# Shared feed-forward blocks in another order on TensorE, with two buffers for the block's rows

## The diff under test

In the twelve blocks the groups of the first product and the second product become functions of their own. The transposes of the next block stand between this block's third and fourth group, and the next block's first group between this block's fourth group and its second product. `xh` and `xl` get room for two blocks. ScalarE and VectorE make the next block's halves before the gelu and the gate of the fourth group, and no longer after it. The first group waits for `xl` as a whole; before, its terms on `xh` could run ahead of that wait. The second product goes row tile by row tile (`i` outside, `j` inside). The experts' order is not changed.

```diff
-    keep["xh"], keep["xl"] = (sb(n, [P, DT, NB], FP16) for n in ("xh", "xl"))
+    keep["xh"], keep["xl"] = (sb(n, [P, 2 * DT, NB], FP16) for n in ("xh", "xl"))
...
+    def halves_of(stage, m, name):
+        return keep[name][:, bass.ds((m & 1) * DT, DT) if stage is shared else slice(0, DT), :].rearrange("p t n -> p (t n)")
...
-        def shared_block(m, u, more=None, between=None):
-            ffn(shared, m, s1, s2, more or (shared, m + 1, 1 - u), between=between)
-
+        def shared_pair(m, u, j, between=None):
+            if j == 0:
+                shared.until(pe, "xl", of(shared, "xl", m, 1))
+            shared.until(pe, "act", of(shared, "act", m, j + 1 - shared.banks))
+            rows = slice(u * DT, (u + 1) * DT)
+            high, low = (keep[n][:, rows, :] for n in ("xh", "xl"))
+            for half in range(2):
+                lo = (half * SH_PAIRS + j) * P
+                for dt in range(DT):
+                    for i, (a, x) in enumerate([(s1[0], high), (s1[0], low), (s1[1], high)]):
+                        mm = nc.tensor.matmul(psH[j][:, half * NB:(half + 1) * NB], a[:, dt, lo:lo + P], x[:, dt, :],
+                                              start=(dt == 0 and i == 0), stop=(dt == DT - 1 and i == 2))
+            mm.then_inc(shared.sem["h_mm"], 1)
...
+        def shared_output(m, between=None):
+            shared.until(pe, "y_ready", of(shared, "y_ready", m))
+            for i in range(NBT):
+                for j in range(SH_PAIRS):
+                    if i == 0:
+                        shared.until(pe, "actl", of(shared, "actl", m, j + 1))
...
+                mm.then_inc(shared.sem["y_mm"], 1)
+
+        def shared_block(m, u, last=False, between=None):
+            shared_pair(m, u, 1, between)
+            shared_pair(m, u, 2, between)
+            if not last:
+                row_transposes(shared, m + 1, 1 - u)
+            shared_pair(m, u, 3, between)
+            if last:
+                row_transposes(expert, 0)
+            else:
+                shared_pair(m + 1, 1 - u, 0)
+            shared_output(m, between)
+
+        shared_pair(0, 0, 0)
         for m in range(2):
             shared_block(m, m)
...
     # ScalarE
+            ahead = more and stage is shared and more[0] is shared
             for j in range(n):
+                if ahead and j == n - 1:
+                    row_high(*more)
...
-            if more:
+            if more and not ahead:
                 row_high(*more)
...
     # VectorE
+            ahead = more and stage is shared and more[0] is shared
             for j in range(n):
-
+                if ahead and j == n - 1:
+                    row_low(*more)
...
-            if more:
+            if more and not ahead:
                 row_low(*more)
```

More of the change, by code:

```diff
@@ L1626, in __init__ @@
         self.sem, self.done, self.rows_done = sem, done, done + (1 if done else 0)
-        self.xh, self.xl = keep["xh"], keep["xl"]
+        self.xh, self.xl = (keep[n][:, 0:DT, :] for n in ("xh", "xl"))
         self.gel, self.actf = (sb(n, [P, 2, NB], FP32) for n in ("gel", "actf"))
@@ L1684, in row_high @@
         act.wait_ge(self.sem["x_mm"], m + self.rows_done + 1)
-        self.nc.scalar.activation(self.xh[:].rearrange("p t n -> p (t n)"), self.psX[:], ACT.Copy).then_inc(self.sem["xh"], 1)
+        self.nc.scalar.activation(self.xh.rearrange("p t n -> p (t n)"), self.psX[:], ACT.Copy).then_inc(self.sem["xh"], 1)
     def gelu(self, act, m, j):
@@ L1703, in row_low @@
         dve.wait_ge(self.sem["xh"], m + self.rows_done + 1)
-        self.nc.vector.tensor_tensor(self.xl[:].rearrange("p t n -> p (t n)"), self.psX[:],
-                                     self.xh[:].rearrange("p t n -> p (t n)"), ALU.subtract).then_inc(self.sem["xl"], 1)
+        self.nc.vector.tensor_tensor(self.xl.rearrange("p t n -> p (t n)"), self.psX[:],
+                                     self.xh.rearrange("p t n -> p (t n)"), ALU.subtract).then_inc(self.sem["xl"], 1)
     def gate(self, dve, m, j):
@@ L1938, in feed_forward @@
     xrow = sb("xrow", [P, 2, NBT, D], FP32)
-    xh, xl = keep["xh"], keep["xl"]
+    xh, xl = (keep[n][:, 0:DT, :] for n in ("xh", "xl"))
     gel = sb("gel", [P, 2, NB], FP32)
@@ L2348, in ffn @@
                     between()
-        def shared_block(m, u, more=None, between=None):
-            ffn(shared, m, s1, s2, more or (shared, m + 1, 1 - u), between=between)
+        def shared_pair(m, u, j, between=None):
[11 more added lines that the diff above has]
+            mm.then_inc(shared.sem["h_mm"], 1)
+            if between:
+                between()
+        def shared_output(m, between=None):
[4 more added lines that the diff above has]
+                        shared.until(pe, "actl", of(shared, "actl", m, j + 1))
+                    for s, (a, x) in enumerate([(acth, s2[0]), (acth, s2[1]), (actl, s2[0])]):
+                        mm = nc.tensor.matmul(psY[i][:, 0:D], a[:, j, i * P:(i + 1) * P], x[:, j, :],
+                                              start=(j == 0 and s == 0), stop=(j == SH_PAIRS - 1 and s == 2))
+                    if between:
+                        between()
+                mm.then_inc(shared.sem["y_mm"], 1)
[11 more added lines that the diff above has]
+        shared_pair(0, 0, 0)
         for m in range(2):
@@ L2381, in _ @@
         pe.wait_ge(table_ready, 1)
-        shared_block(NSH - 1, 1, (expert, 0), next_place)
+        next_place()
+        shared_block(NSH - 1, 1, True, next_place)
         def weights_ready(e, u, last):
@@ L2395, in row_high @@
             stage.until(act, "xT_mm", of(stage, "xT_mm", m, 1))
-            nc.scalar.activation(xh[:].rearrange("p t n -> p (t n)"), psX[:], ACT.Copy).then_inc(stage.sem["xh"], 1)
+            nc.scalar.activation(halves_of(stage, m, "xh"), psX[:], ACT.Copy).then_inc(stage.sem["xh"], 1)
         def ffn(stage, m, gate_bias, more, beside=None, rows=NB):
@@ L2551, in row_low @@
             stage.until(dve, "xh", of(stage, "xh", m, 1))
-            nc.vector.tensor_tensor(xl[:].rearrange("p t n -> p (t n)"), psX[:], xh[:].rearrange("p t n -> p (t n)"),
-                                    ALU.subtract).then_inc(stage.sem["xl"], 1)
+            nc.vector.tensor_tensor(halves_of(stage, m, "xl"), psX[:], halves_of(stage, m, "xh"), ALU.subtract).then_inc(stage.sem["xl"], 1)
         def ffn(stage, m, bias, more, result, beside=None, rows=NB):
```

## What the kernel has to compute

```python
x = x + _L0_xattn_ref(_layernorm(x), ctx, ctx, mask, Wq, bq, Wk, bk, Wv, bv, Wo, bo, 16)
x = x + _L0_ffn_ref(_layernorm(x), Ws1, bs1, Ws2, bs2, We1, be1, We2, be2, Wr, br)
...
def _geglu(h):
    a, g = jnp.split(h, 2, axis=-1)
    return a * jax.nn.gelu(g, approximate=False)
xf = x.reshape(-1, Dm)                        # 4096 rows of 256
ys = _geglu(xf @ Ws1 + bs1) @ Ws2 + bs2       # the shared part: 256 -> 2 x 512 -> 256
...                                           # router: the top 2 of 12 experts, weights w
h = jnp.einsum('nd,edh->enh', xf, We1) + be1[:, None, :]
yE = jnp.einsum('enh,ehd->end', _geglu(h), We2) + be2[:, None, :]
return (ys + jnp.einsum('end,ne->nd', yE, w)).reshape(B, T, Dm)
```

## The kernel as it stood

| What | Value |
|---|---|
| time, median of 3 runs | 1055.14 us (1048.85 to 1058.56) |
| profiled execution, its time | 1045.75 us |
| profiled execution, its span | 1044.0 us |
| TensorE matmul, busy | 939.9 us (90% of the span) |
| VectorE, busy | 713.3 us (68%) |
| ScalarE, busy | 568.2 us (54%) |
| gelu in the twelve blocks, mean of 48 | 473 ns |
| gate in the twelve blocks, mean of 48 | 482 ns |
| copy to `acth`, mean of 48 | 411 ns |
| subtraction to `actl`, mean of 48 | 420 ns |
| weight piece copied to high on ScalarE, mean of 12 | 513 ns |

### Its profile

How to read it: one execution, slowest core, us unless ns; L and a number is a source line. 1 busy time by engine, 2 the same in 40 slices (tenths; PEclk the granted TensorE clock), 3 DMA queues, 4 the chain that set the end, 5 groups by cost and what they waited for, 6 DMA issues and landing times.

```text
span 1044.0 us, 26850 instructions
## 1 busy us (share of the span) xinstructions
PE 939.9 (90%) x7515; PEld 691.4 (66%) x7515; DVE 713.3 (68%) x1842; ACT 568.2 (54%) x1276; POOL 375.3 (36%) x537
## 2 busy tenths in 40 slices
PE   5578999999998787979999899999799999999996
PEld 4223445445454344857887698888588888888885
DVE  5676778888877725646886666777457667667753
ACT  2126565565655565324543665767346666666653
POOL 5310212445445263132420443445223443433342
PEclk9879999999999999989999999999999999999998
DMA  4553324263552042137654553555214544535232
GB/s 148 139 107 73 104 73 105 82 183 98 132 152 85 24 159 66 62 127 273 218 196 131 152 135 48 140 134 143 41 34 132 143 91 98 138 49 142 44 54 42
DMA packets 107927, 117.34 MB, mean 112 GB/s; under 512 B 20396, under 2 KB 99960, under 8 KB 107648
## 3 DMA queue, kind: packets, MB, share of 16 engines
q1 hardware_dynamic: 87168, 67.97, 23.5%
q0 software_dynamic: 20064, 47.20, 18.1%
q10 hardware_dynamic: 560, 0.53, 0.1%
HBM read 73.91 MB, written 38.87 MB: 108 GB/s over the span
## 4 chain that ended last, share of the span: by engine, by line
PE 42%; DMA 5%; issue 4%; DVE 2%; ACT 1%; DVEq 1%; SPq 0%; POOL 0%; ACTq 0%; POOLq 0%
PE ff_psH L2316 25%; PE ff_psY L2343 14%; DMA ff_xrow<-expert_in 2%; PE ff_psX L2270 2%; PE ff_psH L2285 2%; DVE ff_actf L2569 1%; DMA ff_xrow<-xn 1%; PE ff_psY L2300 1%; DMA ff_x<-out_dram 1%; DMA expert_in<-ff_zeros 1%; DVE ff_actl L2562 1%; ACT ff_gel L2410 0%; DMA out_dram<-ff_x 0%; POOL out_dram L2251 0%; SPq L1982 0%
## 5 line engine op out<-in xcount | busy, mean ns | idle before, releaser
L2316 PE MATMUL ff_psH<-xh,ff_wx 128*128 128x256 f16 (+1 forms) x1776 | 270.6, 264 | 14.5 <-issue 10.4
L2316 PE MATMUL ff_psH<-xl,ff_wx 128*128 128x256 f16 (+1 forms) x888 | 218.1, 264 | 0.0
L1126 DVE TENSOR_REDUCE fast_negm<-fast_psS 128x2 f32<-128x512 f32 x256 | 168.2, 685 | 68.4 <-PE fast_psS L514 67.3
L886 ACT ACTIVATE fast_PT<-fast_psT 128x512 f32<-128x512 f32 x256 | 147.1, 596 | 104.3 <-PE fast_psT L546 104.2
L2251 POOL DMA_INDIRECT out_dram<-ff_ysc,ff_trow x78 | 124.4, 1595 | 200.1 <-ACT ff_ysc L2458 184.6
L2316 PEld LDWEIGHTS ff_psH<-xh,ff_wx 128*128 128x128 f16 x1776 | 167.4, 99 | 36.6 <-issue 14.8
L2569 DVE SCALAR_TENSOR_TENSOR ff_actf<-ff_psH,ff_b1T,ff_gel 128x256 f32<-128x256 f32 (+1 forms) x234 | 105.5, 453 | 102.6 <-ACT ff_gel L2410 100.8
L2410 ACT ACTIVATE ff_gel<-ff_psH,ff_b1T 128x256 f32<-128x256 f32 (+1 forms) x234 | 104.6, 450 | 81.5 <-PE ff_psH L2316 66.7
L2343 PE MATMUL ff_psY<-ff_wx,ff_acth 128*128 128x256 f16 x792 | 132.4, 273 | 0.9 <-DVE ff_actl L2562 0.7
L514 PE MATMUL fast_psS<-fast_Kz,fast_Qs 128*128 128x512 f16 x256 | 100.5, 397 | 32.4 <-DVE fast_negm L1126 23.6
L2405 ACT ACTIVATE ff_acth<-ff_actf 128x256 f16<-128x256 f32 (+1 forms) x282 | 110.5, 392 | 32.8 <-DVE ff_actf L2569 31.2
(11 more groups left out here) (276 smaller groups left out, 1678.7 us busy)
## 6 DMA issues: line engine op xcount, KB each, us to landing
ff_st<-in_L_ffn_We_dram POOLq DMA_DIRECT2D x12, 1536.0 KB, 8.5
ff_xrow<-expert_in SPq DMA_DIRECT2D x41, 256.0 KB
ff_st<-in_L_ffn_We_dram POOLq DMA_DIRECT2D x12, 768.0 KB, 10.0
fast_Qs<-qstk SPq DMA_DIRECT2D x48, 128.0 KB
fast_xbuf<-in_x_dram SPq DMA_DIRECT2D x8, 512.0 KB, 5.2
fast_words<-in_mask_BxSxS_bk_dram SPq DMA_DIRECT2D x8, 512.0 KB
fast_xres<-in_x_dram SPq DMA_DIRECT2D x8, 512.0 KB, 4.0
out_dram<-fast_x1s SPq DMA_DIRECT2D x8, 512.0 KB, 5.2
```

The lines of the kernel that those rows point to most:

```text
L886: nc.scalar.activation(PT[:, n % NPT, :], psT[n % 2][:], ACT.Exp).then_inc(sem["exp_done"], 1)
L1126: nc.vector.tensor_reduce(negm[:, two(b), t, 2 * p:2 * p + 2], src, AX.X, ALU.max, negate=True).then_inc(sem["max_done"], 1)
L2316: mm = nc.tensor.matmul(psH[j % stage.banks][:, (half + 1) * NB - rows:(half + 1) * NB], a[:, dt, lo:lo + P], x[:, dt, NB - rows:], start= ...
```

## Expected

The prediction took TensorE to set the shared stage's pace, with the low half missing a new deadline. Added waits per block plus 1.3 us for each of two transfers summed to about +9 to +10 us: 1064 us, range 1055 to 1071.

## On the chip

Run time went up by 1.1%.

The changed kernel takes 1064.27 us (median of 6 runs, 1058.73 to 1068.0) against 1052.68 us for the kernel before on the same chip: 11.6 us more, a ratio of 1.0112 with a 95% interval of 1.0081 to 1.0143 (8.5 to 15 us). The profiled execution took 1064.55 us and its span is 1062.8 us.

What follows compares the result with a forecast made beforehand.

Steps and rivals of the forecast that it cites:

- TensorE sets the pace and the change has little to remove: Shared stage: TensorE nearly never idles; removable waits before the second product are 1.3 us in block 2, 0.5 in three comparison blocks.
- The copy and the subtraction take 1.27 us, against 1.31 that there are: Low half's way after the transposes: ScalarE copy 0.58 us plus VectorE subtraction 0.69, against one TensorE group of 1.31.
- Waits by kind of block: Low half comes 4.9 us after a second product (plain), 5.4 (pieces), 5.8 (comparisons); TensorE wants it at 4.5.
- plain block: Block without pieces or comparisons ahead of the subtraction: about +0.5 us against the period before, counted for one block.
- block with comparisons: Block where VectorE computes an expert comparison of 1.75 us ahead of the subtraction: +0.95 us in each of three.
- block with pieces: Block with expert weight pieces, 0.56 us on VectorE and 0.51 on ScalarE, ahead of the halves: +1.0 in each of three.
- Block 2: Block 2 of the shared stage: +1.2 us against its period before.
- Two transfers fix times: Rows transposed at 480.29 come no earlier, with a group now behind them (+1.3); experts' first rows follow block 9's later result (+1.3).
- The sum: Block terms and both transfers over the shared stage: about +9 to +10 us, giving 1064 us.
- The larger chance, 0.53: Whole kernel's time within 1% of before: 0.53; slower by over 1% had 0.43, faster by over 1% 0.04.

## Looking back

### Why the prediction was right, and where it missed

The main cause of the 11.6 us is that the next block's first group now stands ahead of the second product and needs the low half 1.31 us after the transposes, while it arrives 0.4 to 2.6 us later than that. In the trace TensorE waits 13.8 us for it in 11 blocks, where it waited for none. With the group behind the second product again the waits for the low half are gone, and the kernel is 5.8 us over the kernel before and not 11.6. Edits that aim at the lateness alone bring the 11.6 us down as follows: four matmuls on the high half ahead of the wait, waits of 7.4 us and a loss of 7.7; transposes and halves one group earlier, 5.4 and 7.1; expert work behind the fourth group, 10.1 and 6.0; all three together, 3.3 and 6.9. The first two are not clear of the scatter by themselves. So a third to a half of the loss is shown to be this lateness and what hangs on it, and the loss does not follow the waits one to one.

- **TensorE sets the pace and the change has little to remove.** Right. The gain was put at 1.3 us in block 2 and 0.5 in each of three blocks; 1.5 and 1.6 in all are what those waits had cost.
- **The copy and the subtraction take 1.27 us, against 1.31 that there are.** The durations were right (0.61 and 0.70), but the way between them was left out. Two buffers make the address depend on the block, and register instructions behind the wait put 0.35 us ahead of the copy and 0.31 ahead of the subtraction: 1.97 us, in block 1 with nothing else on the way. In blocks 3 and 10 of the same kernel, where the subtraction's address is fixed, it starts 0.04 us after the copy and TensorE waits 0.43 and 0.42 us and not 0.72. With the loops written out, so that all addresses are fixed, the waits of 0.72 fell to 0.40 to 0.49; the time did not fall.
- **Waits by kind of block.** A plain block was put at 0.5 us more, and block 3 is 0.6; the wait of block 1 (0.9 with what it costs beyond the idle time) was not counted. The period of a block with comparisons was put at 0.95 us more and is 1.05 more (9.93 against 8.88). A block with pieces was put at 1.0, and two are 1.26 more (9.61 against 8.35); the third, block 4, waits 1.98 us and is 3.8 more, of which 1.6 are the clock. Block 2 was put at 1.2, and its wait went from 1.33 to 2.64 us.
- **The clock.** Not foreseen, and the largest missing term in the trace: after the waits of 2.64 and 1.98 us, stretches of 15 matmuls each ran at 1.2 GHz and cost 3.2 us. Both stretches are gone in the kernels with earlier halves and with the expert work moved, whose times are 6 to 7 us lower; with the four matmuls ahead of the wait one such stretch is left, behind a transfer.
- **Two transfers fix times.** Right in kind, too large in size. Two groups (2.6 us) now lie between block 2's transposes and block 9's result. But block 2's rows were transposed 16.6 us after the stage's start and 17.2 before, and block 9's result comes 0.6 us after its product where it was 2.1, as it no longer waits for a comparison on VectorE. From block 9's finished result to the experts' transposes it is 14.9 us and was 14.6. In sum the trace leaves 0.8 of the 2.6 us.
- **The sum.** The terms add up to 10.15 us, 7.55 for the blocks and 2.6 for the two groups; said were 9 to 10 and 1064 us. The trace has 10.8 for the blocks, 3.2 for the clock and 0.8 for the transfers, so the parts missed in both directions. The medians say 11.6 us (8.5 to 15), and a forecast of 9 to 10 lies inside that interval. That 1064.27 us is so near to 1064 is in part luck: the forecast started from 1055.14 us for the kernel before, whose median over six runs is 1052.68, and so stood for 8.9 us. The larger chance, 0.53, was on a change within 1%; measured is 1.12%.

What stays open: with the waits for the halves almost gone, 6.9 us over the kernel before remained, and by the trace 3.9 us are three groups that now lie between the two transfers. With the group, the halves, the transposes and the row order all put back, and only two buffers and the wait for the whole low half left, 3.9 us were still there. In that kernel's trace a wait of 0.22 us (0.38 with what it costs beyond the idle time) stood in each of six blocks, all with a computed address, and none in the three blocks with a fixed one; that is 2.3 us. By these figures a fixed address (0.3 us earlier) or four matmuls on the high half ahead of the wait (0.44 us) would remove most or all of it, which is an estimate: no run had one of them in the old order, and fixed addresses, tried in another arrangement, did not shorten the time.

### What to carry to other kernels

Before a group of TensorE's work is moved ahead, add up the whole way to its input: the operations, what stands ahead of them in each engine's order, and the gaps between them, and set it against the TensorE work left in between. When TensorE is already dense, such a pipeline has little to give (3.1 us here) and each missed deadline costs more than its idle time. Work that is put behind a transfer with a fixed arrival, or ahead of a result that starts the next transfer, can be on the path even when the engine never idles. A second buffer whose address depends on a loop's counter is not free where it is used right behind a wait (a gap of 0.3 us each time here, though no run shows what it costs in the median).

### What the runs showed of the hardware

- Register instructions behind a wait delay ScalarE's copy to 0.35 us after its releaser (in block 1, where ScalarE stood idle) and VectorE's subtraction to 0.31 to 0.35 us; with the wait on the instruction itself it was 0.03 to 0.04 us on either engine.
- TensorE's granted clock fell for 15 matmuls each after single waits of 2.64 and 1.98 us in otherwise busy stretches, but not after waits of 1.14 to 1.47 us that came once per block of 9.6 to 9.9 us. In the other kernels 13 to 15 matmuls ran so after waits of 2.77, 2.64, 2.37, 2.18 and 2.11 us, and none after others of 3.91, 3.57, 2.77, 2.67, 2.26 and 1.98 us. So the length of a single wait does not decide it.
- A wait costs 0.16 us more than the idle time shown. The Trainium skill, TensorE: Matmul & The Clock Gate, sections "Single matmul latency" and "Back-to-back issue gap", gives 272 ns for one matmul of 256 columns and 109 ns from one to the next at 2.4 GHz, as estimates from its formulas; the trace agrees, with 273 ns and 0.11 us.
